# Two graph layers and two routed expert layers: stages in sequence, rebuilt as streams of chunks with W1 loaded per tile

### What is the reference?

```python
x = x + gnn0(layernorm(x), adj)      # (eps*x + adj@x) @ W1 + b1, rmsnorm, silu, @ W2 + b2      (hidden 512)
x = x + moe0(layernorm(x))           # 8 experts, top 2, gelu, hidden 512
x = x + gnn1(layernorm(x), adj)      # Xp = x@W_a; A = Xp@Xp.T; A/(|A_i| |A_j|); leaky; mask by adj > 0;
                                     # softmax; att@x + bias; elu
x = x + moe1(x)                      # 16 experts, top 2, relu, hidden 256; layernorm(x + moe)*gamma + beta
# in moe1 the x that enters is layernorm(x) of the residual stream
```

### What was edited?

The diff rewrites most of the kernel (some 2300 lines); it computes the same. What it does:

- Both routed layers have three chunks of 20, 20 and 24 token tiles. The plan of times is written out per chunk. The attention graphs of a chunk are planned as soon as that chunk of the first layer is stored, among the expert tiles of the next chunk, and the second layer's first chunk among the attention graphs of the third.
- Each graph is a stream of its own with fractional times per part; Combine is merged into Attention. Some work moves from VectorE to ScalarE (the first layer's and the last normalization).
- W1 is no longer held in SBUF: ScalarE issues a DMA from DRAM for each expert tile into a ring of four buffers. W2 and the biases of both layers are loaded ahead into their own buffers.
- The transposed x and the result y of a tile share a PSUM bank, alternating with the parity of the tile.
- The powers -0.5 (up to three for a graph step on GpSimd) become one operation per step on 6 columns, and one per pair of graphs in the last normalization.
- The zero fills are cut into pieces and issued by the sync queue during the first graphs.

```diff
-FIRST_CHUNKS = (28, 36)
-SECOND_CHUNKS = (20, 22, 22)
+FIRST_CHUNKS = (20, 20, 24)
+SECOND_CHUNKS = (20, 20, 24)
...
-    def __init__(self, first, second, B):
...
+    def __init__(self, first, second):
+        b0, b1, b2 = first
+        self.mlp = Clock(-4.0, (33, 6.9), (7, 4.5))
+        self.route = {b0.number: Clock(102.0, (40, 1.5)), b1.number: Clock(171.0, (40, 1.5)),
+                      b2.number: Clock(247.0, (40, 0.9))}
+        self.scatter = {b0.number: Clock(148.0, (40, 1.75)), b1.number: Clock(219.0, (40, 1.35)),
+                        b2.number: Clock(275.0, (48, 1.28))}
+        self.experts = {b0.number: self.tiles(b0, 234.0, 2.0), b1.number: self.tiles(b1, 334.0, 3.0),
+                        b2.number: self.tiles(b2, 482.0, 2.9)}
+        self.gather = {b0.number: Clock(338.0, (10, 7.5)), b1.number: Clock(487.0, (10, 8.0)),
+                       b2.number: Clock(650.0, (12, 8.0))}
+        self.attention = {b0.number: Clock(340.0, (11, 8.8), (6, 6.0)), b1.number: Clock(490.0, (11, 8.8), (6, 6.0)),
+                          b2.number: Clock(652.0, (13, 8.5), (6, 6.0))}
+        self.weights = 262.0
...
+        start = {0: (465.0, 493.0, 655.0), 1: (612.0, 660.0, 775.0)}
...
+                gated = self.attention[b2.number][graphs - 1 + Attention.DEPTH]
+                route = gated + 1.0
+                scatter = route + 27.0
+                experts = scatter + 2 * chunk.T * 1.28 + 3.0
...
-    def copy_W1(self, eng, copy, layer, n, e):
-        if n >= 2:
-            eng.wait_ge(self.hid_summed, n - 1)
-        copy(self.W1[:, n % 2, 0:layer.F], self.c.W1[:, bass.ds(e * layer.F, layer.F)]).then_inc(self.W1_done, 1)
+    def fetch_W1(self, act, layer, n, e):
+
+        w = n % self.W1_RING
+        if n >= self.W1_RING:
+            act.wait_ge(self.hid_summed, n - self.W1_RING + 1)
+        act.dma_start(self.W1[:, w, 0:layer.F], layer.W1[bass.ds(e * P, P), :]).then_inc(self.W1_in[w], 16)
...
+    def pool_powers(self, pool, clock):
+        for s in range(1, self.B + self.POW_OF["gate"]):
+            yield clock[s + self.POW]
+            graph = {of: s - lag for of, lag in self.POW_OF.items() if 0 <= s - lag < self.B}
...
+            pool.tensor_tensor(self.powers[:, s % 2, own], self.squares[:, s % 2, own],
+                               self.c.neg_half[:, own], ALU.pow).then_inc(self.powers_done, 1)
...
+            def zeros():
+                for k, dram in enumerate(scratch["x_rows"]):
+                    for i, (row, count) in enumerate(zero_pieces(dram)):
+                        yield plan.mlp[2 + 4 * k + 0.5 * i]
+                        sp.dma_start(dram[row:row + count * P, :].rearrange("(p r) d -> p r d", p=P),
+                                     kept[:, 56:56 + count]).then_inc(zeroed_sem[k], 16)
...
-            for dram in scratch["x_rows"]:
-                act.dma_start(dram.rearrange("(p r) d -> p r d", p=P),
-                              c.zero_row[:].unsqueeze(1).to_broadcast([P, dram.shape[0] // P, D])).then_inc(zeroed, 16)
```

More of the change, by code:

```diff
@@ L367, in pool @@
[L367 to L393, removed]
@@ new lines, with power, powered, wait_square_free @@
+    PLACE = dict(x=0, rms=2, gate=4)
+    def power(self, buf, of, n):
+        k = self.PLACE[of]
+        return buf[:, (n + self.POW_OF[of]) % 2, k:k + 2]
+    def powered(self, of, n):
+        return n + self.POW_OF[of]
+    def wait_square_free(self, eng, of, n):
+        if self.powered(of, n) > 2:
+            eng.wait_ge(self.powers_done, self.powered(of, n) - 2)
+    def sync(self, sp, clock, n):
+        yield clock[n + self.lag["load"]]
+        if n >= 2:
+            sp.wait_ge(self.stats_done, n - 1)
+        sp.dma_start(tiles(self.xs, n, 2), token_rows(self.x_dram, n, 2)).then_inc(self.x_in[n % 2], 16)
+        if n >= 2:
+            sp.wait_ge(self.adj_turned, n - 1)
+        sp.dma_start(self.adj[:, n % 2], self.adj_rows[n]).then_inc(self.adj_in[n % 2], 16)
@@ new lines, in scalar @@
+    def scalar(self, act, clock, n):
+        gate, layer, lag = self.gate, self.layer, self.lag
+        yield clock[n + lag["xln"]]
+        act.wait_ge(self.neg_mean_done, n + 1)
+        if n >= 2:
+            act.wait_ge(self.agg_summed, n - 1)
+        for h in range(2):
+            op = act.activation(self.xln[:, n % 2, h], self.xs[:, 2 * n + h], ACT.Identity,
+                                bias=self.neg_mean[:, n % 2, h:h + 1],
+                                scale=self.power(self.powers, "x", n)[:, h:h + 1])
+        op.then_inc(self.xln_done, 1)
+        yield clock[n + lag["aggT"]]
+        act.wait_ge(self.agg_summed, n + 1)
+        if n >= 2:
+            act.wait_ge(self.hid_summed, 2 * n - 2)
+            act.wait_ge(self.prod_done, n - 1)
+        act.copy(self.aggT[:, n % 2], self.agg_ps[:, 0:256]).then_inc(self.aggT_done, 1)
+        yield clock[n + lag["rms"]]
+        act.wait_ge(self.rms_spread, n + 1)
+        if n >= 2:
+            act.wait_ge(self.hid_done, 2 * n - 2)
+        act.copy(self.rms[:, n % 2], self.rms_ps[:, 0:256]).then_inc(self.rms_done, 1)
+        yield clock[n + lag["silu0"]]
+        self.scalar_silu(act, n, 0)
+        yield clock[n + lag["silu1"]]
+        self.scalar_silu(act, n, 1)
+        yield clock[n + lag["gate_xln"]]
+        if n == 28:
+            for zeroed in layer.zeroed:
+                act.wait_ge(*zeroed)
+        gate.scalar_norm(act, layer, n, self.power(self.powers, "gate", n))
+        yield clock[n + lag["gate_xT"]]
+        gate.scalar_copy(act, layer, n, self.gate_ps)
@@ L609, in __init__, with graphs @@
         self.y_dram = y_dram[0:self.NT * P, :]
+    def graphs(self):
+        return range(self.first // 2, (self.first + self.T) // 2)
     def loads(self):
@@ L865 @@
     RING = 4
+    W1_RING = 4
     def __init__(self, nc, sem, sb, c, bank, route, scattered, chunks):
@@ L1065, in pool, with __init__ @@
                                     self.kept[:, t], None).then_inc(self.scattered[chunk.number], 16)
-class Combine:
-    RING = 2
-    def __init__(self, sem, sb, c, xs, kept, route, experts, layer, B):
-        self.c, self.xs, self.kept, self.route, self.experts, self.layer = c, xs, kept, route, experts, layer
-        self.chunk_of = [k for k in layer.chunks for _ in range(k.T // 2)]
-        self.y = sb("m_y", [P, self.RING, 4, D])
+class Attention:
+    lag = dict(sum0=0.70, sum1=0.78, stats=0.86, meanvar=0.93, var_eps=0.97, neg_mean=1.13, xln=1.18, adj_load=0.55,
+               turn=1.45, xT=1.55, xp=1.70, xpT=1.80, A=1.98, squares=2.30, positive=2.45, leaky=2.56, penalty=2.72,
+               spread=3.14, score=3.20, masked=3.34, neg_max=3.47, exp=3.58, e_turn=3.85, inv_sum=3.90, eT=3.93,
+               out=4.08, h=4.27, h_exp=4.36, t=4.52, x=4.60, gate_stats=4.66, gate_meanvar=4.76, gate_var_eps=4.84,
+               gate_neg_mean=5.14, gate_xln=5.20, gate_turn=5.42, gate_xT=5.50, gate_sum=5.64, logits=5.82)
+    POW = 0.02
+    POW_OF = dict(x=1, mag=3, gate=5)
+    PLACE = dict(x=0, mag=2, gate=4)
+    DEPTH = 6
+    RING = 4
+    NEG_SLOPE = -0.2
+    def __init__(self, sem, sb, c, bank, w, xs, kept, route, experts, gate, first, second, B):
+        U = 2
+        self.c, self.B, self.xs, self.kept, self.gate = c, B, xs, kept, gate
+        self.route, self.experts, self.first, self.layer = route, experts, first, second
+        self.w = w
+        self.chunk_of = [k for k in first.chunks for _ in range(k.T // 2)]
+        self.adj_rows = w["adj"].rearrange("b (h p) m -> b p h m", p=P)
+        self.y = sb("m_y", [P, self.RING, 2, D])
@@ L1083, in __init__ @@
+        self.w_in = [sem(f"c_w_in{i}") for i in range(2)]
         self.first_done = sem("m_first_done")
-        self.x_done = sem("m_x_done")
+        self.moe_done = sem("m_moe_done")
         self.stats_done = sem("m_stats_done")
@@ new lines, in sync, with pool_gather @@
+    def sync(self, sp, clock, first, n):
+        yield clock[n - first + self.lag["adj_load"]]
+        if n == 0:
+            sp.wait_ge(self.gate.gate_done, self.B)
+        if n >= 3:
+            sp.wait_ge(self.masked_done, n - 2)
+        sp.dma_start(self.adj[:, n % 3].rearrange("p (h m) -> p h m", h=2), self.adj_rows[n]
+                     ).then_inc(self.adj_in[n % 3], 16)
+    def pool_gather(self, pool, chunk, clock):
+        first = chunk.first // 2
+        for n in range(first, first + chunk.T // 2):
+            for m in range(4):
+                t, k = m // 2, m % 2
+                yield clock[n - first + 0.25 * m]
+                if n == first and m == 0:
+                    self.experts.wait_stored(pool, chunk)
+                if n >= self.RING and m == 0:
+                    pool.wait_ge(self.moe_done, n - self.RING + 1)
+                rows = self.kept[:, 2 * n + t] if k == 0 else self.y[:, n % self.RING, t]
+                pool.indirect_dma_start(rows, None, chunk.y_dram, bass.IndirectOffsetOnAxis(
```

(251 more changed lines are left out.)

1338 lines of the change are left out of this document (499 added, 839 removed).

### What does the profiler show before the change?

How to read it: one execution, slowest core, us unless ns; L and a number is a source line. 1 busy time by engine, 2 the same in 40 slices (tenths; PEclk the granted TensorE clock), 3 DMA queues, 4 the chain that set the end, 5 groups by cost and what they waited for, 6 DMA issues and landing times.

```text
span 1319.7 us, 25399 instructions
## 1 busy us (share of the span) xinstructions
PE 961.4 (73%) x6489; PEld 863.4 (65%) x6489; DVE 766.8 (58%) x3102; ACT 617.4 (47%) x1899; POOL 695.7 (53%) x783
## 2 busy tenths in 40 slices
PE   2399998984799989999557666767777666798400
PEld 1299997873799988889445555656666665677400
DVE  2177777763544445555268778776444344557654
ACT  0134444332465646556357776765554334466300
POOL 1034333788377234443368851782472777356674
PEclk9599998886799989999667888996998778899755
DMA  6963221211243233332732211221242434345322
GB/s 160 320 196 86 61 59 39 67 51 43 76 124 121 75 89 89 88 86 75 170 120 69 69 53 33 74 75 46 82 128 64 118 112 121 106 125 147 96 65 52
DMA packets 187050, 126.34 MB, mean 96 GB/s; under 512 B 26400, under 2 KB 177056, under 8 KB 186784
## 3 DMA queue, kind: packets, MB, share of 16 engines
q1 hardware_dynamic: 144752, 77.96, 21.0%
q0 software_dynamic: 16384, 33.59, 8.8%
q10 hardware_dynamic: 25776, 13.17, 3.4%
HBM read 69.87 MB, written 54.79 MB: 94 GB/s over the span
## 4 chain that ended last, share of the span: by engine, by line
PE 46%; POOL 16%; issue 14%; DVE 9%; ACT 6%; ACTq 3%; DMA 2%; SPq 2%; DVEq 1%; POOLq 0%
PE bank L975 16%; PE bank L966 12%; POOL x_rows L1064 6%; POOL l_y L1564 5%; PE bank L448 4%; PE bank L401 3%; ACTq L1824 3%; PE bank L957 2%; PE bank L426 2%; POOL m_y L1112 1%; ACT c_e L1400 1%; PE bank L230 1%; ACT kept L238 1%; POOL l_rstd L1574 1%; ACT c_junk L1362 1%
## 5 line engine op out<-in xcount | busy, mean ns | idle before, releaser
L975 PE MATMUL bank<-experts_W,e_hidT 128*128 x1828 | 287.9, 295 | 81.6 <-DVE e_y L1041 36.5
L1019 ACT ACTIVATE e_hidT<-bank,experts_b 128x128 f32<-128x128 f32 x914 | 269.3, 365 | 125.5 <-PE bank L966 124.5
L975 PEld LDWEIGHTS bank<-experts_W,e_hidT 128*128 128x128 f32 x1828 | 241.5, 200 | 114.7 <-issue 114.3
L966 PE MATMUL bank<-e_xT,e_W 128*128 128x128 f32 x1828 | 272.6, 287 | 0.6 <-DVE r_hit L799 0.6
L966 PEld LDWEIGHTS bank<-e_xT,e_W 128*128 128x128 f32 x1828 | 245.4, 203 | 0.8 <-DVE r_hit L799 0.8
L1041 DVE TENSOR_TENSOR e_y<-bank,experts_b 128x128 f32<-128x128 f32 x315 | 91.6, 291 | 198.3 <-PE bank L975 192.3
L1112 POOL DMA_INDIRECT m_y<-y_rows,b_slot x128 | 127.9, 999 | 80.2 <-DMA y_rows<-e_y 47.0
L1564 POOL DMA_INDIRECT l_y<-y_rows,d_slot x128 | 126.2, 986 | 62.0 <-issue 34.9
L1064 POOL DMA_INDIRECT x_rows<-kept,d_slot x128 | 129.2, 1009 | 49.7 <-issue 34.2
L1064 POOL DMA_INDIRECT x_rows<-kept,b_slot x128 | 124.7, 974 | 56.6 <-issue 37.3
L1000 ACT COPY e_W<-experts_W 128x256 f32 x173 | 69.6, 404 | 148.5 <-PE bank L966 138.5
(11 more groups left out here) (167 smaller groups left out, 1762.7 us busy)
## 6 DMA issues: line engine op xcount, KB each, us to landing
e_x<-x_rows SPq DMA_DIRECT2D x155, 128.0 KB
y_rows<-e_y SPq DMA_DIRECT2D x155, 128.0 KB, 1.8
a_adj<-in_adj SPq DMA_DIRECT2D x32, 256.0 KB, 3.0
c_adj<-in_adj SPq DMA_DIRECT2D x32, 256.0 KB, 2.7
x_rows<-zero_row ACTq DMA_DIRECT2D x1, 5056.0 KB, 36.6
xs<-in_x SPq DMA_DIRECT2D x32, 128.0 KB, 2.2
experts_W<-in_L_ffn_W SPq DMA_DIRECT2D x16, 256.0 KB, 4.4
experts_W<-in_L_ffn_w SPq DMA_DIRECT2D x16, 256.0 KB, 6.4
```

Of the source, the lines that this page charges most:

```text
L966: mm = pe.matmul(self.hidT_ps[n % 2][:, P * k:P * k + P], self.W1[:, n % 2, P * k:P * k + P], self.xT[:, n % 2], start=True, stop=True)
L975: mm = pe.matmul(self.y_ps[:, 0:D], self.hidT[:, n % 2, P * k:P * k + P], self.c.W2[:, bass.ds(e * (layer.K * D) + k * D, D)], start=(k == 0),
L1019: op = act.activation(self.hidT[:, n % 2, P * k:P * k + P], self.hidT_ps[n % 2][:, P * k:P * k + P], ACT.Gelu if layer.gelu else ACT.Relu, ...
```

### How long did it take before?

| what | before |
|---|---|
| time, median of 3 runs | 1320.12 us (1318.42 to 1324.62) |
| the profiled execution: time, span of its profile | 1321.43 us, 1319.7 us |
| TensorE matmuls, busy share | 961.4 us, 73% |
| TensorE weight loads | 863.4 us, 65% |
| VectorE | 766.8 us, 58% |
| GpSimd | 695.7 us, 53% |
| ScalarE | 617.4 us, 47% |
| mean granted TensorE clock (share of full) | 0.867 |

### Faster or slower?

The kernel now needs 5.9% more time.

| | before | after |
|---|---|---|
| time, median | 1321.28 us (4 runs, 1318.42 to 1324.62) | 1399.86 us (4 runs, 1394.19 to 1403.45) |
| ratio, 95% interval | | 1.059 (1.0544 to 1.0636) |
| span of the profiled execution | 1319.7 us | 1392.3 us |
| busy us: TensorE, VectorE, ScalarE, GpSimd | 961, 767, 617, 696 | 986, 714, 714, 644 |
| first expert product | 337.5 us | 262.9 us |

A forecast was written before the change was run, and what follows sets the result against it. The prediction took the kernel to run stage after stage, each bounded by a different engine. Gains of 28, 50, 90 and 90 us sum to 258; 1320 - 258 + 80 for W1 loads = 1142, forecast as 1140 us, range 1060 to 1230.

The forecast's parts named there:

- The fills and the early route give back 78: Before the first experts: zero fills moved to the sync queue give back about 28 us, routing and scattering 20 token tiles early 50.
- Overlap of attention and experts gives 90: Mixed stage: attention run alongside the experts fills the third of TensorE left idle over some 270 us, gaining 90 us.
- The W1 loads cost 80: Mixed stage: 322 loads issued by ScalarE at 0.6 to 1 us each make ScalarE the bound, giving back 80 us.
- The prediction's way to the slower side: Mixed streams: each W1 load holds ScalarE 1.06 us, all engines wait, overlap is lost, 1340 us; chance of slower 0.05.
- The last chunk takes 245 us after the attention: After attention: route, scatters, gathers, 63 tiles at 1.2 us and finish take about 245 instead of some 400 us; 90 net.

### Why was the prediction wrong?

The forecast was 1140 us, between 1060 and 1230, and faster with 0.93. The kernel took 1399.86 us, 5.9% slower. The spans of the profiles fall into three parts; the last column is what the terms of the prediction's sum make of the old kernel's:

| us | before | changed | changed, relu for gelu | by the prediction's sum |
|---|---|---|---|---|
| to the first expert product | 337.5 | 262.9 | 263.2 | 260 |
| from there to the last exp of the attention | 579.0 | 774.8 | 698.9 | 635 |
| from there to the end | 403.2 | 354.6 | 351.3 | 248 |

The first part came out. The second is 140 us longer than the sum has it, the third 107.

**The main cause of the slowdown is exchanges of ScalarE's function table.** Mixing attention graphs (exp) with the first layer's expert tiles (gelu) makes ScalarE alternate between two functions that do not share a table. Each exchange takes 1.283 us, and there are 82 instead of 7. With relu in place of gelu, which leaves 7 loads, the changed kernel took 1313.73 us, 86 us less and slightly faster than the old one (ratio 0.994, 0.9925 to 0.9962). The same substitution in the old kernel changed it by 2 us. So the exchanges cost the whole slowdown of 79 us, and 7 more. The prediction's sum has no term for them: this is the step that failed. It counted ScalarE's busy time as work that can be reordered at will, and added only the W1 loads, but the order itself adds instructions. The 7 loads of the old profile were there to be read, as one cost per change of stage.

The Trainium skill, page "ScalarE: Activation LUTs", section "Table sets: the hidden batching unit", says that relu is in every set and tells kernels to group functions by set; the 7 loads left with relu agree. The same page of the Trainium skill, section "What ACT_TABLE_LOAD costs", gives some 1.28 us for the load and 1.38 more for a drain. The load is 1.283 us here, but it follows the last instruction within 0.02 us in the timeline, and 75 loads fewer gave 86 us, 1.15 each; no second part of that size shows.

**Without the exchanges the kernel would still have missed the forecast by 174 us** (1313.73 against 1140). Other terms were off too. Each run tried one change alone, so the gains cannot be added up. Step by step:

- *The fills and the early route give back 78.* Right: the first expert product moved from 337.5 to 262.9 us, 75.
- *Overlap of attention and experts gives 90.* Not borne out against the old kernel. Within the changed kernel the mixed order is worth 66 us: with the attention planned behind the experts it took 1383.18 us, and corrected for three table loads that is 66 us more than the mixed order without gelu. But even without the exchanges the middle part takes 699 us where the old kernel, stage after stage, takes 579. Of the 120 more, some 67 are an estimate for tiles of the last layer that now lie there (51 instead of 3, at 1.40 us); for the same work it is still some 53 us longer. The borders of chunks, below, are a likely part of the reason; it was not tried.
- *The W1 loads cost 80.* Wrong. They hold ScalarE 0.34 us each, not 0.6 to 1, and issued by the sync queue instead they left the time within its interval (1392.75 us, 7 less). The 0.6 to 1 was scaled from a single old load of 1.06 us; the 16 of that source line took between 0.38 and 1.27. The prediction's way to the slower side, 1340 us because each load would hold ScalarE 1.06 us, had the outcome's side but not its cause.
- *The last chunk takes 245 us after the attention.* It took 355 (1037.7 to 1392.3). The scatter took 99 us, not 61, because GpSimd alternated it with gathers of the last layer's first chunk; planned behind it, these let it end 36 us sooner and the time fell by 22 us, to 1377.59. The 63 tiles took 122 us (1184.7 to 1306.5), not 76: 1.2 us a tile is ten TensorE records at the pace of the first layer's experts (95.6 us for 818), which fill TensorE, where a steady tile of the last layer takes 1.60 us in the changed kernel and 1.40 in the old one. At 1.60 they are 101 us; the other 21 lie in single longer gaps between tiles, whose cause stays open.
- *Nothing was charged for the shared bank.* With x and y in banks of their own the steady tile took 1.40 us again and the kernel 1388.73 us, 11 less, which the intervals barely tell apart.
- *Nothing was charged for the borders of chunks.* In the run with the attention behind the experts the exps spread over 404 us; the old kernel needs 246 for the same 32 graphs, one every 8 us. Between the last exp of a chunk and the first of the next lie 40 and 54 us there, some 79 more than two steps of the old kernel, and every engine is under half busy at the first border (700 to 725 us: TensorE 10 of 25). The other 79 are graphs that follow each other more slowly, most of them in the third chunk (12 us a graph), where tiles of the last layer run beside them. No run has the borders taken out, and how much of them the mixed order hides stays open.

### What carries over to other kernels?

Before work of two stages is mixed on one engine, write down what that engine must change between them: here table loads of 1.28 us, up to four for one attention graph and 82 in all, cost 86 us, more than the 66 that the mixed order was worth. Take the period of a tile from the distance between two starts of the same instruction, not from the sum of busy times. And a queue that serves two streams in a fixed order, as GpSimd's scatters and gathers, needs the stream that something waits for planned in front.

### What did the runs show of the hardware?

- Where the activation that needs a table load of 1.283 us waits for TensorE, the load came after that wait and not in it: 20 of the 38 loads for the experts' gelu stood behind 41.5 us of waiting.
- Issuing a load of 256 or of 128 KB with the row taken from a register held ScalarE 0.34 us alike; the 322 of them moved to another queue changed the time by no more than its interval.
